# Folded weights stored layer by layer, and group norm's power ahead of the wait for the weights

## The diff under test

Group norm's power on ScalarE (a logarithm and an exponential) stands ahead of the wait for the weights, and the exponentials of the two A matrices behind it. GpSimd negates these ahead of its fold and not behind it, with a signal of its own. VectorE signals after each m1 layer; SyncE's queue stores each m1 layer as it is signalled, in two transfers, and the m2 tiles in two transfers behind the fourth m1 layer. At the start of the second phase the second item's weights are loaded behind the first item's rows of x.

```diff
@@ -295,7 +295,7 @@
         loaded = sem("loaded")
         x_loaded = sem("x_loaded")
         passed = sem("passed")
-        folded = sem("folded")
+        m1_folded, m2_folded, a_signed = sem("m1_folded"), sem("m2_folded"), sem("a_signed")
         walls_out = sem("walls_out")
         consts = sem("consts")
         pool_chain = sem("pool_chain")
@@ -387,11 +387,17 @@
                 sp.dma_start(dst[:, :] if len(dst.shape) == 2 else dst[:], a[name]).then_inc(loaded, 16)
             assert len(loads) == N_LOADS
             sp.dma_start(vall["m1"][:, :, V_OUT:V_OUT + C], a["m1_wo"]).then_inc(loaded, 16)
-            sp.wait_ge(folded, 3)
-            for k in ("m2", "m1"):
-                sp.dma_start(wall_dram[k].rearrange("l p w -> p l w"), wall[k][:]).then_inc(walls_out, 16)
-                sp.dma_start(vall_dram[k].rearrange("l p w -> p l w"), vall[k][:]).then_inc(walls_out, 16)
-            sp.wait_ge(walls_out, 64)
+            sp.wait_ge(a_signed, 1)
+            for l in range(N_M1):
+                sp.wait_ge(m1_folded, l + 1)
+                sp.wait_ge(prep_ev, l + 1)
+                sp.dma_start(wall_dram["m1"][l], wall["m1"][:, l, :]).then_inc(walls_out, 16)
+                sp.dma_start(vall_dram["m1"][l], vall["m1"][:, l, :]).then_inc(walls_out, 16)
+                if l == N_M1 // 2:
+                    sp.wait_ge(m2_folded, 1)
+                    sp.dma_start(wall_dram["m2"].rearrange("l p w -> p l w"), wall["m2"][:]).then_inc(walls_out, 16)
+                    sp.dma_start(vall_dram["m2"].rearrange("l p w -> p l w"), vall["m2"][:]).then_inc(walls_out, 16)
+            sp.wait_ge(walls_out, 16 * (2 * N_M1 + 2))
             end_phase(sp, 0)
 
             def load_pre(m):
@@ -479,9 +485,9 @@
             def body(q, first, left):
                 if first:
                     load_pre(q)
-                    load_pre(q + 1)
                     sp.wait_ge(ph.pads, 4)
                     block_rows(q)
+                    load_pre(q + 1)
                     load_post(q)
                     store_bc(q)
                     load_b_cols(q)
@@ -584,6 +590,9 @@
             nc.gpsimd.tensor_copy(gate_of[:], iota_u[:]).then_inc(consts, 1)
 
             pool.wait_ge(loaded, ALL_LOADED)
+            pool.wait_ge(a_exp, 2)
+            nc.gpsimd.tensor_scalar(vall["m2"][:, :, V_A], al2[:], -1.0, None, ALU.mult)
+            nc.gpsimd.tensor_scalar(vall["m1"][:, :, V_A:V_A + NS], al1[:], -1.0, None, ALU.mult).then_inc(a_signed, 1)
             W, V = wall["m2"], vall["m2"]
             col = COLS["m2"]
             for l in range(N_M2):
@@ -602,10 +611,7 @@
                     nc.gpsimd.tensor_copy(W[:, l, col[c]:col[c] + 1], small2[:, j, l:l + 1])
                 nc.gpsimd.tensor_scalar(V[:, l, V_OUT:V_OUT + C], wo2[:, l, :], nw2[:, l:l + 1], None, ALU.mult)
                 nc.gpsimd.tensor_scalar(V[:, l, V_DIAG["m2"]:V_DIAG["m2"] + P], ident[:], small2[:, 3, l:l + 1], None, ALU.mult)
-            pool.wait_ge(a_exp, 2)
-            nc.gpsimd.tensor_scalar(vall["m2"][:, :, V_A], al2[:], -1.0, None, ALU.mult)
-            nc.gpsimd.tensor_scalar(vall["m1"][:, :, V_A:V_A + NS], al1[:], -1.0, None, ALU.mult)
-            pool.drain().then_inc(folded, 1)
+            pool.drain().then_inc(m2_folded, 1)
             end_phase(pool, 0)
 
             def scan_part():
@@ -746,14 +752,14 @@
         @block.scalar
         def _(act):
             nc.scalar.preload_act_table_set(LN_EXP)
-            act.wait_ge(loaded, ALL_LOADED)
-            nc.scalar.activation(al2[:], al2[:], ACT.Exp).then_inc(a_exp, 1)
-            nc.scalar.activation(al1[:], al1[:], ACT.Exp).then_inc(a_exp, 1)
             act.wait_ge(consts, N_CONSTS)
             act.wait_ge(gn_var, 1)
             nc.scalar.activation(gn[:, 3, :], psum[:, 1, 0:B], ACT.Ln, bias=eps_c).then_inc(act_chain, 1)
             act.wait_ge(act_chain, 1)
             nc.scalar.activation(gn[:, 3, :], gn[:, 3, :], ACT.Exp, scale=-0.5).then_inc(gn_rstd, 1)
+            act.wait_ge(loaded, ALL_LOADED)
+            nc.scalar.activation(al2[:], al2[:], ACT.Exp).then_inc(a_exp, 1)
+            nc.scalar.activation(al1[:], al1[:], ACT.Exp).then_inc(a_exp, 1)
 
             dtc = COLS["m1"]["dt"]
             for l in range(N_M1):
@@ -763,7 +769,6 @@
             act.wait_ge(prep_mm, N_M1 + 1)
             for j in range(2 * E):
                 nc.scalar.activation(b1[:, j:j + 1], psum[:, 4, j:j + 1], ACT.Identity, bias=b1_raw[:, j:j + 1])
-            act.drain().then_inc(folded, 1)
             end_phase(act, 0)
 
             def scan_part():
@@ -1364,10 +1369,9 @@
                 nc.vector.tensor_copy(W[:, l, W_BC:W_BC + DI].rearrange("p (r j) -> p r j", r=4), wbc)
                 nc.vector.tensor_copy(W[:, l, col["conv_b"]:col["conv_b"] + 1], small1[:, 0, l:l + 1])
                 nc.vector.tensor_copy(W[:, l, col["dt_b"]:col["dt_b"] + 1], small1[:, 1, l:l + 1])
-                nc.vector.tensor_scalar(V[:, l, V_DIAG["m1"]:V_DIAG["m1"] + P], ident[:], small1[:, 2, l:l + 1], None, ALU.mult)
+                nc.vector.tensor_scalar(V[:, l, V_DIAG["m1"]:V_DIAG["m1"] + P], ident[:], small1[:, 2, l:l + 1], None, ALU.mult).then_inc(m1_folded, 1)
             for e in range(E):
                 nc.vector.tensor_scalar(w1[:, e, :], w1_raw[:, e, :], lng[:, e:e + 1], None, ALU.mult)
-            dve.drain().then_inc(folded, 1)
             end_phase(dve, 0)
 
             def scan_part():
```

## What the kernel has to compute

```python
def _gn(v, G=32, eps=1e-05): ...            # group norm of x, no weights
x = x + _L0_conv_ref(_gn(x), ...)           # 2 Mamba2 blocks: in_proj, conv, scan over time, gate, norm, out_proj
t = _to_tokens(x)                           # 8 images x 1024 tokens x 64 channels
t = t + _L1_attn_ref(_ln_t(t), ...)         # 6 Mamba1 layers: in_proj, conv, selective scan, gate, out_proj
t = t + _L1_ffn_ref(_ln_t(t), ...)          # 8 experts, top 2, GELU
x = _from_tokens(t, x)
```

## The kernel as it stood

| | |
|---|---|
| time, median of 3 runs (lowest to highest) | 4046.32 us (4045.28 to 4049.77) |
| the profiled execution: its time, its span | 4051.41 us, 4049.3 us |
| busy share of the span: PE, DVE, ACT, POOL | 85%, 92%, 57%, 84% |
| mean granted clock of TensorE | 0.981 |
| start of the first phase's stores, first work of the second phase | 45.26 us, 56.55 us |

### Its profile

One profiled execution on the slowest core, in us unless ns is written; L12 is line 12 of the kernel. 1 busy time (PEld: TensorE's weight loads), 2 busy tenths in 40 slices (PEclk: granted clock), 3 DMA queues, 4 the chain that ended last, 5 costly groups with the idle time before them and its releaser, 6 DMA issues.

```text
span 4049.3 us, 39813 instructions
## 1 busy us (share of the span) xinstructions
PE 3429.0 (85%) x9168; PEld 1316.6 (33%) x9168; DVE 3733.9 (92%) x2710; ACT 2315.7 (57%) x2754; POOL 3414.1 (84%) x1914
## 2 busy tenths in 40 slices
PE   3888888888888888888888888888888888876888
PEld 1333333333333333333333333333333333332222
DVE  3999999999999999999999999999999999995556
ACT  2444444454666665666656666666666666644565
POOL 3999999999999999999999999999999999992000
PEclk8999999999999999999999999999999999998999
DMA  5555556665656555565555565555556555552322
GB/s 159 187 201 199 194 194 202 200 195 189 210 183 197 192 193 198 186 199 194 191 196 191 192 199 192 191 197 189 197 193 192 197 188 195 199 180 95 121 98 93
DMA packets 268491, 745.08 MB, mean 184 GB/s; under 512 B 57888, under 2 KB 76064, under 8 KB 268288
## 3 DMA queue, kind: packets, MB, share of 16 engines
q1 hardware_dynamic: 268416, 744.22, 55.6%
HBM read 687.79 MB, written 22.74 MB: 175 GB/s over the span
## 4 chain that ended last, share of the span: by engine, by line
PE 34%; issue 21%; POOL 20%; DVE 12%; DMA 6%; ACT 4%; SPq 1%; POOLq 1%; DVEq 0%; ACTq 0%
PE psum L1100 19%; POOL prod L630 14%; PE psum L1120 6%; DVE psum L1386 4%; DVE hst L1399 3%; PE psum L1088 3%; DMA bc_rows<-rows 3%; DVE hst L1396 2%; DMA b_cols<-bc_rows 2%; PE psum L1297 2%; PE psum L1110 2%; PE psum L1286 1%; ACT y L907 1%; POOL dtu L672 1%; POOL dt L663 1%
## 5 line engine op out<-in xcount | busy, mean ns | idle before, releaser
L630 POOL TENSOR_TENSOR prod<-hst,c_sb 128x1024 f32<-128x1024 f32 x1024 | 2401.3, 2355 | 190.5 <-PE psum L1100 134.6
L1100 PE MATMUL psum<-prod,ident 128*128 128x512 f32 x4096 | 1983.9, 607 | 294.8 <-POOL prod L630 252.5
L1399 DVE TENSOR_TENSOR_SCAN hst<-dA,psum 128x1024 f32<-128x1024 f32 x896 | 2048.3, 2286 | 28.9
L1386 DVE TENSOR_TENSOR psum<-dtu,psum 128x1024 f32<-128x1024 f32 x896 | 1083.6, 1209 | 34.9 <-PE psum L1088 31.0
L1100 PEld LDWEIGHTS psum<-prod,ident 128*128 128x128 f32 x4096 | 749.7, 190 | 1107.8 <-issue 555.3
L790 ACT ACTIVATE dA<-dt,wpost 128x1024 f32<-128x1024 f32 x672 | 756.4, 1142 | 311.5 <-POOL dt L663 189.3
L1088 PE MATMUL psum<-bcp,select 128*128 128x512 bf16 x1792 | 538.2, 382 | 193.1 <-DVE hst L1399 132.4
L1120 PE MATMUL psum<-xin,wpre 128*128 128x512 f32 (+1 forms) x960 | 395.3, 616 | 25.9 <-DMA xin<-R 23.2
L1088 PEld LDWEIGHTS psum<-bcp,select 128*128 128x128 bf16 x1792 | 144.2, 97 | 793.6 <-issue 347.5
L834 ACT ACTIVATE raw<-psum 128x512 f32<-128x512 f32 x128 | 75.9, 595 | 520.6 <-PE psum L1120 520.6
L642 POOL TENSOR_TENSOR own_in<-dtu,b_row 128x1024 f32<-128x1024 f32 x128 | 302.1, 2360 | 0.1
(11 more groups left out here) (159 smaller groups left out, 2545.0 us busy)
## 6 DMA issues: line engine op xcount, KB each, us to landing
c_sb<-bc_rows SPq DMA_DIRECT2D x1024, 512.0 KB, 3.8
b_row<-bc_rows SPq DMA_DIRECT2D x128, 512.0 KB, 4.7
gbc<-gate_rows SPq DMA_DIRECT2D x64, 512.0 KB, 7.8
xin<-stage SPq DMA_DIRECT2D x192, 128.0 KB, 4.0
wpre<-wall_dram_m SPq DMA_DIRECT2D x48, 322.0 KB, 5.1
xin<-R SPq DMA_DIRECT2D x64, 128.0 KB, 3.5
bc_rows<-rows SPq DMA_DIRECT2D x64, 128.0 KB, 4.1
wpre<-wall_dram_m SPq DMA_DIRECT2D x16, 386.0 KB, 4.5
```

Source lines behind the costliest of these rows:

```text
L630: nc.gpsimd.tensor_tensor(prod[g_par(s)][:], hst[s % 4][:], c_sb[s % 4][:], ALU.mult).then_inc(ph.prod, 1)
L1100: i = nc.tensor.matmul(ypsum[:, h, :], ident[:], prod[g_par(s)][:, h * HL:(h + 1) * HL], start=(s == 0), stop=(s == NS - 1))
L1386: nc.vector.tensor_tensor(bbc_flat[g_par(s)], dtu[q.par][:], bbc_flat[g_par(s)], ALU.mult).then_inc(ph.dbu, 1)
L1399: nc.vector.tensor_tensor_scan(hst[s % 4][:], dA[s % 4 if q.m1 else q.par][:], bbc_flat[g_par(s)], 0.0, ALU.mult, ALU.add).then_inc(ph.sca ...
```

## Forecast, written ahead of the run

The first phase was taken as a chain, the 64 items behind it only starting earlier: 39.7 + 4.7 + 2.1 = 46.5 us instead of 56.5, so 4046.3 less 10.0 gives 4036.3 us; likeliest 4036.5, range 4032.5 to 4040.5.

## Measured

Change in run time: -0.26%.

| | before | after |
|---|---|---|
| time, median (lowest to highest), 9 runs each | 4051.82 us (4045.28 to 4053.99) | 4037.06 us (4034.08 to 4043.30) |
| the profiled execution: its time, its span | 4051.41 us, 4049.3 us | 4034.08 us, 4031.8 us |
| mean granted clock of TensorE in it | 0.981 | 0.984 |
| first phase (its end is GpSimd's first clear of xin) | 56.55 us | 46.38 us |
| second phase (to GpSimd's clear of wr) | 3622.2 us | 3620.7 us |

The ratio of after to before is 0.9974 with a 95% interval of 0.9965 to 0.9983; of 4051.82 us that is 10.5 us less (6.9 to 14.2). (The quotient of the two medians alone would be 0.9964.) The profiled pair differs by 17.5 us: 10.2 in the first phase, 1.5 in the second, 5.8 in the third, where the change touches nothing.

The account below looks back on a forecast made before the run.

Parts of the forecast that it names:

- The danger that the prediction named: First phase: a GpSimd fold slowed by the VectorE fold beside it would delay m2 and make the gain smaller; no size given.
- 4.7 of transfer and 2.1 fixed: First phase's end: m2 and two m1 layers, 1.86 MB, take 4.7 us at 395 GB/s, plus 2.1 us fixed.
- The later load of the second item's weights: Second phase's start: next to no gain, because the first rows of x wait for GpSimd's pads, done at 58.5 us.
- settle into a worse order: The 64 items: transfers and waits costing 0.2 us more each, 13 us, giving 4049 us; chance of slower 0.04.
- Taken from the median of 4046.3: Whole kernel: the first phase's 10.0 us gain subtracted from the earlier median of 4046.3 us gives 4036.3 us.
- the likeliest case: Whole kernel: a time of 4036.5 us, in a range of 4032.5 to 4040.5; chance of over 0.2% faster 0.68.

## Review

### Why the forecast of the gain held and the forecast of the time did not quite

The prediction said that the first phase is a chain from the weights over normalization, fold (VectorE's of the six m1 layers, GpSimd's of the two m2 layers) and stores, worth a constant. That held, and it is the main cause: folded layers are now stored while others are folded and R is normalized before the weights land, so the first phase ends at 46.38 us instead of 56.55 (46.5 was forecast). Beyond these 10.2 us nothing of the change stands out of the spread: with the changed kernel's first phase stretched back to 56.4 us, by clears of an unused tile on GpSimd, the ratio to the kernel before is 0.9997 (0.9988 to 1.0006, that is 4.9 us less to 2.4 more). That 46.5 came so close is in part luck: the two misses named below, late weights and a shorter GpSimd fold, cancel each other.

Point by point:

- Group norm's power, now ahead of the wait for the weights, was forecast at about 22 us, with R normalized before the weights are there. Held: 21.9 and 25.7 us.
- The store queue was forecast to stand until GpSimd's fold of m2 ends, at 39.7 us. It went on at 39.5, although the weights landed 0.7 us later than in the trace of before: from their landing GpSimd took 9.3 us to its end (30.09 to 39.43), where the forecast had 10.3. Its fold of the first m2 layer took 4.07 us (31.58 to 35.65), where it had taken 4.94 beside the normalization (29.47 to 34.41). The danger that the prediction named, this fold slowed by VectorE's beside it, did not come.
- The m1 fold was forecast to last the 8.8 us of before (29.5 to 38.3). It took 9.9 (30.09 to 39.98). The two layers folded while GpSimd began an m2 layer took 2.2 and 2.1 us, the others 1.3 to 1.5; before, only one m1 layer met such a beginning (2.2 us). The first VectorE product of weights and taps and the second show it, beside a small GpSimd instruction and beside GpSimd's own product:

```profile
30.48 0.42 DVE L1366 TENSOR_TENSOR wall_m<-in,cw 128x256 f32<-128x256 f32 x1
...
30.66 0.43 POOL L594 TENSOR_SCALAR vall_m<-al 128x2 f32<-128x2 f32 x1 [13.85 <-ACT al L762]
...
31.58 0.76 POOL L601 TENSOR_TENSOR wall_m<-in,cw 128x256 f32<-128x256 f32 x1
...
31.79 0.83 DVE L1366 TENSOR_TENSOR wall_m<-in,cw 128x256 f32<-128x256 f32 x1
```

  The Trainium skill's page "SBUF — State Buffer", section "SBUF: two separate sides", says that VectorE and GpSimd share a port pair, and that an instruction of VectorE with two SBUF inputs and one of GpSimd that reads SBUF exclude each other from it: the one that starts first holds it for its whole length. The trace agrees: 0.42 and 0.83 us. The miss cost nothing, because the last m1 layer was folded at 40.05 us, while the queue was still issuing the stores of m2 (39.51 to 40.41).
- From the end of the m2 fold to the end of the phase 6.8 us were forecast, 4.7 of transfer and 2.1 fixed. It took 6.9.
- That stores running under the m1 fold slow it was not in the sum, and rightly: with the four stores gathered behind the fold it took the same 9.9 us (29.11 to 38.99). The VectorE product took 0.42 us with no store on its way, and 0.42 to 0.43 for the three layers folded at 34.0, 35.3 and 37.6 us, with stores running at 211 to 240 GB/s. The same section of the Trainium skill's page "SBUF — State Buffer" says that a DMA cannot be slowed by a computing engine nor slow it. The trace agrees for the engine's side, by these numbers; for the DMA's side no run here shows it.
- The later load of the second item's weights was forecast to bring next to nothing. From the phase's end to the first projection the traces show 6.50 us before and 6.38 after, and 6.41 with group norm's power moved alone, where the loads stand in the old order; this part was not run by itself.
- That the 64 items might settle into a worse order: they did not; the second phase took 3622.2 us before and 3620.7 after.

The step that failed is the last: "Taken from the median of 4046.3". That median, 4046.32, came from three runs; with six more beside them the kernel before stands at 4051.82, 5.5 us higher, and at 4047.60 in 33 runs on another occasion, spread over 10.3 us. The measured ratio, applied to 4051.82, gives 4041.3 us, outside the range of 4032.5 to 4040.5, though the changed kernel's own median, 4037.06, is inside; three of its nine runs, 4041.58 to 4043.30, are not. A range of 8 us was drawn around a sum that was good to half a microsecond, and left out how far the program moves from run to run. For the same reason the difference of the two medians, 14.8 us, and that of the two profiles, 17.5 us, say more than the change does. That the changed kernel's own median came within 0.6 us of the likeliest case, 4036.5, is therefore luck too. Of the 33 runs of before and the nine of the changed kernel, those at an equal granted clock differ by 10.7 to 11.9 us at three of four clocks: at 0.984 before averages 4045.9 and after is 4034.1, at 0.983 it is 4048.4 against 4036.5, at 0.981 it is 4053.3 against 4042.6. At 0.982 it is 4052.7 against a single run of 4037.0.

How the two parts share the gain was not split in the prediction. In the profiles the stores by layer, with group norm's power left behind the wait, end the first phase at 49.2 us (7.4 us less), the early power, with the stores left as they were, at 54.8 (1.7 less): there the stores start only behind ScalarE's bias adds for the experts, which no store needs. The change with its four stores gathered, waiting only for what they read, ends it at 50.4.

### What to carry to other kernels

Let a store wait for the tiles that it reads, one by one, and not for all engines: here that ended the phase 7.4 us earlier with the power left behind the wait, and 8.5 us earlier (46.4 against 54.8) with the power ahead of it. Of the 10.8 us that the whole change is worth from the landing of the weights, 5.0 are stores that run during the fold; the other 5.8 are normalization that stood in front of it and work, w1 and b1, that no store needs. A short result that others need, such as a reciprocal root, belongs ahead of a wait that it doesn't depend on: behind the wait ScalarE began it at 29.7 us, ahead of it at 21.4, with its input there at 21.2 or 21.3. Where a gain is 0.25% of the time, read it from the phase that it changes, and draw the range of the time from the spread of many runs of before.

### What the runs showed of the hardware

The length of the third phase goes with TensorE's granted clock in it: 0.92 over the 370.5 us of the kernel before, 0.93 over the 364.7 of the changed one. TensorE waits 2.94 us at the edge of a tile for VectorE's product; these are the lines in the timeline of the kernel before and in that of the changed one, and the two windows behind each:

```profile
3744.24 3.11 PE L1297 MATMUL psum<-hid,w 128*64 128x512 f32 x8 [2.94 <-DVE hid L1511]
3747.28 1.97 PE L1301 MATMUL psum<-grow,b 8*64 8x512 f32 x4
```

```profile
3744.80:3746.80 2.00, 1.94 (x8) 0.30 (x4) 1.88 (x3) 0.00 (x0) 0.00 (x0) 0.64 0.91 356
3746.80:3748.80 2.00, 2.00 (x6) 0.29 (x4) 0.00 (x0) 0.00 (x0) 0.00 (x0) 0.50 1.01 412
```

```profile
3732.84 2.21 PE L1302 MATMUL psum<-hid,w 128*64 128x512 f32 x8 [2.94 <-DVE hid L1515]
3734.99 1.07 PE L1306 MATMUL psum<-grow,b 8*64 8x512 f32 x4
```

```profile
3733.10:3735.10 2.00, 1.94 (x10) 0.31 (x8) 1.96 (x3) 0.00 (x0) 0.00 (x0) 1.00 1.02 346
3735.10:3737.10 2.00, 2.00 (x10) 0.72 (x12) 0.21 (x1) 0.00 (x0) 0.00 (x0) 1.00 1.01 412
```

The same instructions, behind the same wait, run at half the clock (0.50, 1.2 GHz) in one execution and at the full 2.4 GHz in the other. Of the six such waits in each third phase all six are followed by matmuls slowed to between 2.71 and 3.55 us in the profile of before, and four in that of the changed kernel; the other two take 2.21. In the four other profiles two of the six run at full clock where the phase took 364.7 us (the changed kernel with its first phase stretched), one where it took 368.5 and 370.6, and none where it took 370.7. What decides it was not tried. By these profiles, of different kernels, the moment at which the phase starts is not it alone: with the changed kernel's first phase stretched back to 56.4 us the third phase began at 3677.8 us, 1 us from where the kernel before began it, and took 364.7 us and not 370.5; with group norm's power moved alone it began at 3677.5 us and took 368.5.
